# A selective scan with a mixture of experts: five spare decays a chunk, and an earlier place for a weight load

### What does this kernel compute?

```python
# x: 2 sequences x 4096 tokens x 256, float32
x = x + mamba(layernorm(x))      # two scan branches, y1 - y2, 512 inner channels, 16 states
x = x + moe(layernorm(x))        # 8 experts, 512 hidden, top 2, every expert computed for every token

# the scan, for each channel d and state n
dA_t  = exp(delta_t[d] * A[d, n])
dBu_t = delta_t[d] * u_t[d] * B_t[n]
h     = dA_t * h + dBu_t
y_t[d] = sum_n(h[d, n] * C_t[n])

# the experts
acc += combine[:, e] * (gelu(tokens @ W1[e].T + B1[e]) @ W2[e].T + B2[e])
```

### What does the change do?

`AHEAD` has five units with one spare decay each, where it had ten units with fourteen in all. `spread_group` now waits and issues the first four of the spread's 16 transfers; the load of the second matrices follows it at once, behind its wait for the last use of those before; then come the other twelve.

```diff
-AHEAD = {0: 1, 4: 1, 5: 2, 6: 1, 9: 2, 11: 1, 12: 1, 13: 2, 21: 2, 29: 1}
+AHEAD = {4: 1, 5: 1, 9: 1, 13: 1, 21: 1}
...
                 wait_all(sync, *finished, *used)
-                for jj in range(N4):
+                spread_part(group, (0,))
+
+            def spread_part(group, jjs):
+
+                br = group % BR
+                for jj in jjs:
                     for n in range(N4):
                         sync.dma_start(rep[D32 * n:D32 * (n + 1), group % 2, jj, :, :],
                                        dd[D32 * jj:D32 * (jj + 1), br, :, :]).then_inc(rep_in[group % 2], 16)
...
                             spread_group(c + group // GROUPS, group % GROUPS, ph if group > 1 else None)
+                            if un:
+                                ph.wait_full(sync, ("w2", (ffn_stage(un)[0] - 1) % E, 1))
+                                load_w2(ffn_stage(un)[0])
+                            spread_part(group % GROUPS, range(1, N4))
...
-                        if s == 0 and un:
-                            ph.wait_full(sync, ("w2", (e - 1) % E, 1))
-                            load_w2(e)
```

### What did one profiled run look like?

One profiled execution on the slowest core, in us unless ns is written; L12 is line 12 of the kernel. 1 busy time (PEld: TensorE's weight loads), 2 busy tenths in 40 slices (PEclk: granted clock), 3 DMA queues, 4 the chain that ended last, 5 costly groups with the idle time before them and its releaser, 6 DMA issues.

```text
span 4338.3 us, 54162 instructions
## 1 busy us (share of the span) xinstructions
PE 3778.1 (87%) x13386; PEld 1895.7 (44%) x13386; DVE 3953.8 (91%) x4111; ACT 3068.4 (71%) x4793; POOL 3777.5 (87%) x1676
## 2 busy tenths in 40 slices
PE   5889888888889888988889888888888988889889
PEld 2444444444434434444444444344444444434356
DVE  6999999999999999999999999999999999999951
ACT  4777767677777767777677777767777776777753
POOL 4999989998999899989899998999899989999940
PEclk7989899889998889889889998999999888989999
DMA  5454444545445363453645444454544445354450
GB/s 145 107 135 113 116 118 124 140 106 136 107 110 144 102 156 104 112 132 105 148 106 139 110 113 118 128 141 110 135 108 123 121 116 144 103 131 118 112 171 5
DMA packets 210633, 521.88 MB, mean 120 GB/s; under 512 B 45914, under 2 KB 73186, under 8 KB 210116
## 3 DMA queue, kind: packets, MB, share of 16 engines
q1 hardware_dynamic: 209860, 516.58, 46.9%
q10 hardware_dynamic: 384, 1.05, 0.1%
HBM read 235.26 MB, written 11.67 MB: 57 GB/s over the span
## 4 chain that ended last, share of the span: by engine, by line
PE 34%; DVE 29%; issue 20%; ACT 10%; SPq 2%; POOL 2%; DMA 1%; DVEq 1%; ACTq 0%; POOLq 0%
DVE ring L934 19%; PE bank L489 10%; PE bank L498 10%; PE ybank L471 4%; PE bank L533 3%; DVE ring L917 3%; PE bank L443 3%; DVE acc L962 2%; SPq L1252 2%; DVE bank L896 2%; ACT dA L738 2%; POOL ring L1144 1%; PE bank L481 1%; DVE bank L907 1%; ACT g L751 1%
## 5 line engine op out<-in xcount | busy, mean ns | idle before, releaser
L1144 POOL TENSOR_TENSOR ring<-ring,BC 128x1024 f32<-128x1024 f32 x1024 | 2301.1, 2267 | 301.6 <-DVE ring L934 300.3
L934 DVE TENSOR_TENSOR_SCAN ring<-dA,h,ring 128x512 f32<-128x512 f32 x1824 | 2207.2, 1264 | 112.6 <-ACT dA L738 80.2
L738 ACT ACTIVATE dA<-rep,Asc 128x512 f32<-128x512 f32 x1827 | 1216.0, 686 | 665.3 <-DVE ring L934 642.8
L1132 POOL TENSOR_TENSOR ring<-rep,BC 128x2048 f32<-128x2048 f32 x289 | 1355.1, 4689 | 71.9 <-DMA BC<-bc_rows 48.7
L498 PE MATMUL bank<-w2b,g 128*128 128x256 f32 x4128 | 1125.7, 434 | 167.6 <-ACT g L751 73.6
L489 PE MATMUL bank<-tT,w1b 128*128 128x512 f32 x2064 | 1046.3, 649 | 118.4 <-DVE u L899 69.5
L498 PEld LDWEIGHTS bank<-w2b,g 128*128 128x128 f32 x4128 | 890.1, 221 | 497.6 <-issue 232.7
L489 PEld LDWEIGHTS bank<-tT,w1b 128*128 128x128 f32 x2064 | 393.2, 203 | 752.2 <-issue 618.2
L471 PE MATMUL ybank<-ring,sel 128*32 128x512 f32 x4096 | 606.4, 639 | 81.7 <-DVE zs L943 40.9
L745 ACT ACTIVATE g<-bank,b 128x512 f32<-128x512 f32 x532 | 351.2, 682 | 309.8 <-PE bank L489 307.8
L917 DVE TENSOR_TENSOR ring<-rep,bank 128x2048 f32<-128x2048 f32 x225 | 509.3, 2263 | 35.8 <-PE bank L481 25.2
(11 more groups left out here) (126 smaller groups left out, 2684.3 us busy)
## 6 DMA issues: line engine op xcount, KB each, us to landing
rep<-dd SPq DMA_DIRECT2D x2056, 128.0 KB, 2.3
BC<-bc_rows SPq DMA_DIRECT2D x268, 256.0 KB, 7.5
w1b<-in_w SPq DMA_DIRECT2D x129, 512.0 KB, 4.3
w2b<-in_w SPq DMA_DIRECT2D x129, 512.0 KB, 3.5
xln<-in_x SPq DMA_DIRECT2D x18, 512.0 KB, 5.5
out<-acc SPq DMA_DIRECT2D x18, 512.0 KB, 5.7
x<-in_x SPq DMA_DIRECT2D x17, 512.0 KB, 6.2
ring<-in_w SPq DMA_DIRECT2D x10, 512.0 KB, 9.8
```

Source lines behind the costliest of these rows:

```text
L738: act.activation(dA[DA_SLOT[i]][:, :], rep[:, un // UG % 2, jj, 0, :], ACT.Exp, scale=Asc[:, a:a + 1]).then_inc(dA_done, 1)
L934: dve.tensor_tensor_scan(s, dA[DA_SLOT[i]][:, :], s, h[:, k, i:i + 1], ALU.mult, ALU.add).then_inc(scan_done, 1)
L1132: pool.tensor_tensor(states(pu, 0, N4), rep[:, un // UG % 2, :, 1, :], row, ALU.mult).then_inc(b_pool, 1)
L1144: pool.tensor_tensor(products(pu, 2 * half, 2), states(pu, 2 * half, 2), row, ALU.mult).then_inc(hc_done, 1)
```

### What were the times without the change?

| | before |
|---|---|
| median of 3 runs | 4330.91 us (4329.68 to 4331.19) |
| the profiled execution, its own time | 4340.14 us |
| its span in the profile | 4338.3 us |
| granted TensorE clock, mean | 0.902 |
| VectorE busy | 3953.8 us (91%) |
| TensorE matmul busy | 3778.1 us (87%) |
| GpSimd busy | 3777.5 us (87%) |
| ScalarE busy | 3068.4 us (71%) |

### What happened to the run time?

The edit hardly moved the run time (-0.39%).

The changed kernel took 4317.85 us (median of 13 runs) where the kernel before took 4333.31 us in as many: a ratio of 0.9961 (95% interval 0.9952 to 0.9969), about 17 us faster by the ratio (15.5 us by the medians), where 75 us had been forecast.

A forecast was written before the change was run, and what follows sets the result against it. VectorE, busy 91% of the span, was taken to set the order in most of a chunk. Scans save 163 us, waits return 96, leaving 67; the load adds 8: 4331 - 75 = 4256 us, range 4190 to 4325 us.

The forecast's parts named there:

- ScalarE's lost lead: VectorE's waits for decays: five more a chunk at about 1.2 us each, giving back 96 us over 16 chunks.
- the earlier load: Second matrices' load behind four spread transfers, not sixteen: 65 us can leave the chain, only 8 us counted as gain.
- 144 scans on spares: Nine of fourteen spare decays removed per chunk, over 16 chunks: VectorE loses 1.13 us of work each, 163 us.
- VectorE's own work sets the order: Where scans follow without a gap, in most of a chunk, VectorE's time sets the pace; it is busy 91%.
- The way to a slower kernel: Units 5, 9, 13, 21, 29, with a gelu, each cost 2.4 us: 192 us back against 163, 4360 us; slower 0.14.

### Why was the prediction wrong in size?

The kernel became faster, as forecast, and its 4317.85 us lie within the range of 4190 to 4325 us; but the gain was 17 us (ratio 0.9961), not 75.

The main cause: ScalarE's lost lead cost much more than was counted for it. VectorE's waits for decays rose from 80.2 to 237.7 us, by 157.5, where 96 us had been put. Seven of the nine spares removed from a chunk left a wait at the very scan that had read them, 10.4 us a chunk or 166 us together, and in units 5 to 14 the spares removed had been worth more than they cost. With the earlier load left out and six of the nine removed spares put back, those at units 5 to 13, the kernel took 4294.67 us; with all nine removed, 4327.05 us; the kernel before took 4338.78 us beside them. ScalarE works in program order. At these seven places it makes no decay for 3.9 to 9.3 us, and its lead on three PSUM banks is 3 x 1.26 = 3.8 us of scans. The spares removed had carried VectorE over these blocks.

- The prediction said that 144 scans on spares would save 163 us of VectorE's time. The scans' groups fell from 2207.2 + 535.5 to 2385.6 + 157.5 us, by 199.6 us. The term was too small, for the mean of 2396 ns covers scans from 1257 to 4328 ns, depending on what GpSimd was in the middle of; the 80 left have a mean of 1969 ns.
- It said that five more waits a chunk, at about the present mean of 1.2 us, would give back 96 us. This step failed: the waits for decays rose by 157.5 us, in 101 more waits, and their mean from 1.16 to 1.40 us. The prediction priced them by the mean of the waits that were there, and looked for the danger at the gelus of units 5, 9, 13, 21 and 29 alone. Of a chunk's 10.4 us, 3.3 stand behind the gelus of units 5, 13 and 29; at unit 21's gelu no wait came back, and the place gained 1.6 us. The larger part, 7.1 us, stands elsewhere: 2.5 in unit 7 behind the silu of z, 3.7 in units 12 and 13, where ScalarE also copies the next chunk's inputs, and 1.0 in unit 1, behind waits for TensorE's first matrices.
- It said that VectorE's own work sets the order in most of a chunk. In units 19 to 31 it does: they became 2.0 us a chunk shorter. In units 5 to 14 VectorE was 92 to 98% busy in part because a scan held up by GpSimd counts as busy; there it lost 13.5 us of time on spares and the stretch grew by 2.7 us. The experts' sums on VectorE also waited 24.8 us longer for TensorE and ScalarE, which had no price.
- It gave the earlier load 8 us. With all fourteen spares kept, the earlier load brought a ratio of 0.9988 (0.9968 to 1.0008), 5 us by the medians: near the 8, but no gain is shown. TensorE's wait of 187.4 us for the load did disappear, and its idle time before those instructions fell by only 22 us. That figure counts weight loads too, which run beside matmuls; before matmuls alone the wait was 67.7 us.
- The way to a slower kernel, all five gelus at 2.4 us and 192 us in all, did not come. 157.5 us came back, most of it at other places, and the scans saved 199.6 us, not 163.

What makes ScalarE late differs from place to place. With half of TensorE's first matrices left out, five spares instead of fourteen still raised the waits for decays, from 55.5 to 199.0 us, and gained 31 us instead of 12: so, as far as a half of them can tell, these matrices are not the main reason, though the waits in unit 1 and at the first scans of units 7 and 15 went or nearly went. With ScalarE's gelu and silu cut to a quarter of their columns, the waits under five spares fell from 260.2 to 146.1 us, but only 59 of these 114 us lie at the scans that had lost a spare, a third of what they waited: unit 30's wait and those at the first scans of units 7 and 15 shrank to 0.4 us or less, the one behind the silu from 2.9 to 1.9. What ScalarE waits for in units 12 and 13, which neither of the two relieved, stays open: its timeline there shows waits for TensorE's products of the next chunk's input (2.96 us in unit 12, 0.94 in unit 13) and for the first matrices (0.63 and 2.14 us), and no run parts them.

### What carries over to other kernels?

Price a look-ahead buffer at its place, not by the mean of its kind: compare the longest block in which the producer makes nothing, its waits for other engines included, with the lead that it has left, and expect a stall of about the difference wherever the consumer is otherwise ready (here 2.5 us behind the silu, with 6.6 - 3.8 = 2.8, and 1.6 behind the gelu of unit 29, with 5.9 - 3.8 = 2.1). An instruction that is long because it waits for another engine's hold on memory is counted as busy, so a busy share near 100% need not mean that less work there shortens the kernel. And when a list of such places is cut, time its halves apart: three of these nine removals brought 44 us, and the other six cost 32.

### What did the runs show of the hardware that was not expected?

A scan whose decay lies in SBUF took 1257 ns at best, as one from PSUM does (mean 1264 ns), and up to 4328 ns when GpSimd was in a long product. In the kernel before, 176 of 224 such scans took over 1.4 us, and each of these ended 1.07 to 1.09 us after the GpSimd product in which it had started. The hold works both ways: with 144 fewer such scans GpSimd's busy time fell from 3777.5 to 3656.6 us, its product with C from 2267 to 2208 ns and its product with B from 4689 to 4533 ns, at the same number of instructions.

With half of the first matrices left out, TensorE's mean granted clock, between its levels of 1.2 and 2.4 GHz, was lower (0.848 where the kernel before had 0.902). The matmuls that sum over the states, 4096 in both kernels, took 696 ns each where they had taken 639, and TensorE's busy time fell by only 3778.1 - 3493.0 = 285 us.
